# Attention head loop of an eight-core layer kernel: products on block-diagonal keys, and the first half gathered earlier

### Which function is being tuned?

```python
q = Wq @ layernorm(x) + bq[:, None]      # 128 x 256, 16 heads of 8 rows
k = Wk @ ctx + bk[:, None]               # 128 x 256
v = Wv @ ctx + bv[:, None]
dot = einsum('hdt,hds->hts', q, k) / sqrt(8)     # per head 256 x 256
dot = mask * dot - (1 - mask) * 1e6
out = einsum('hts,hds->hdt', softmax(dot) * mask, v)
x = x + out.reshape(128, 256)
x = x + moe(layernorm(x))       # 16 experts of 176, top 4, and a shared one of 704
x = x + attention(layernorm(x), ctx, ctx, mask)
x = x + moe(layernorm(x))       # 32 experts of 96, top 8
```

### What does the change do?

A new tile `k_bd` holds, for each quad, four blocks of 256 columns; block g has the keys of head g in its 32 partitions and zeros elsewhere. So a product over all 128 partitions gives one head's scores. A unit of the loop is now a pair of heads and one half of the rows (one 512-column product for the maxima, two of 256 columns for the exponentials) instead of one head and both halves. ScalarE and VectorE write the blocks of the first two quads directly from the fill; GpSimd copies those of the other two from `k_st`, between clears and its first weight splits. The values follow two steps behind the exponentials instead of four, fewer dummies are issued, and the first half's sums and values are gathered behind the last scores, ahead of the last set of values. The mean of `mem` moves from ahead of the maxima into the loop.

```diff
--- before.py
+++ after.py
-WARM_START, WARM_PROJ, WARM_HEAD, WARM_LATE = 9, (2, 2, 3), (2, 2, 2, 3, 2, 2, 2, 2, 2), 2
+WARM_START, WARM_PROJ, WARM_EARLY, WARM_HEAD = 9, (2, 1, 2), 2, 1
 WARM_NORM, WARM_SPLIT, WARM_COPY, WARM_EXP = (7, 2, 1), 2, 1, 2
-VALUES_LAG = 4
+VALUES_LAG = 2
...
-FILL_AFTER = {1: (2, 3), 4: (4, 5), 8: (6, 7)}
+FILL_AFTER = {0: (2, 3), 3: (4, 5), 7: (6, 7)}
+DIRECT_BLOCKS = 2
+PAIR = 2
...
-V_AFTER = 6
+V_AFTER = 5
-LAST_VALUES = 10
+POOL_AFTER_BLOCKS = (0.5, 1)
...
+        k_bd = sb("k_bd", [P, QUADS, PER, D], F32R)
-        ps_o, ps_by_sum = ps[5][:, 0:D], ps[4][:, 0:D]
+        ps_o, ps_by_sum = ps[2][:, 0:D], ps[4][:, 0:D]
...
+        def unit_of(i):
+
+            c, at = divmod(i, PER)
+            return (c, *divmod(at, PAIR))
+
+        def block_of(c, g):
+
+            return k_bd[g * SLOT:(g + 1) * SLOT, c, g, :]
+
+        def direct_block(c, g):
+
+            r = slice(g * SLOT, (g + 1) * SLOT)
+            return block_of(c, g), ps_fill(2 * c)[r, :], proj[r, AT_CK:AT_CK + 1]
...
+            pool.memset(k_bd[:, 0, :, :].bitcast(F32), 0.0).then_inc(A["cleared"], 1)
...
+            pool.memset(k_bd[:, 1, :, :].bitcast(F32), 0.0).then_inc(A["cleared"], 1)
...
-            for _ in split(pool, "P", pool.tensor_copy):
-                pass
+            low = Splitter(pool, "P", pool.tensor_copy)
+            for c in range(DIRECT_BLOCKS, QUADS):
+                pool.memset(k_bd[:, c, :, :].bitcast(F32), 0.0).then_inc(A["cleared"], 1)
+                pool.wait_ge(A["cleared"], c + 1)
+                pool.wait_ge(A["stacked"], stacked(2 * c))
+                for g in range(PER):
+                    pool.tensor_copy(block_of(c, g), k_st[g * SLOT:(g + 1) * SLOT, c, :]).then_inc(A["blocks_P"], 1)
+                pool.wait_ge(A["blocks_P"], PER * (c - DIRECT_BLOCKS + 1))
+                low.until(POOL_AFTER_BLOCKS[c - DIRECT_BLOCKS])
+                if low.made:
+                    pool.wait_ge(lo_done["P"], low.made)
+            low.until(GROUPS)
...
-            stack(0)
-            stack(1)
+            for c in range(DIRECT_BLOCKS):
+                act.wait_ge(A["cleared"], c + 1)
+                act.wait_ge(A["filled"], 2 * c + 1)
+                for g in (0, 3):
+                    dst, src, const = direct_block(c, g)
+                    act.activation(dst, src, ACT.Identity, bias=const).then_inc(A["blocks_A"], 1)
+                    if g == 0:
+                        stack(2 * c + 1)
...
             def maximum(i):
-                c, g = divmod(i, PER)
-                if c >= 2 and g == 0:
+                c, t, pair = unit_of(i)
+                if c >= 2 and i % PER == 0:
                     dve.wait_ge(A["q2_built"], c - 1)
                 dve.wait_ge(A["s1"], i + 1)
-                dve.tensor_reduce(neg_max[:, c % 2, :, g * SLOT + ROW_MAX], ps[4 + i % 2][:, :].rearrange("p (t s) -> p t s", t=KT),
+                dve.tensor_reduce(neg_max[:, c % 2, t, :].rearrange("p (g n) -> p g n", g=PER)[:, pair * PAIR:(pair + 1) * PAIR, ROW_MAX],
+                                  ps[4 + i % 2][:, :].rearrange("p (g s) -> p g s", g=PAIR),
...
+            def blocks(c):
+
+                dve.wait_ge(A["cleared"], c + 1)
+                dve.wait_ge(A["filled"], 2 * c + 1)
+                for g in (1, 2):
+                    dst, src, const = direct_block(c, g)
+                    dve.tensor_scalar(dst, src, const, None, ALU.add).then_inc(A["blocks_V"], 1)
+
+            blocks(0)
             dve.wait_ge(consts, N_CONSTS)
             for i in range(HEADS):
+                if i == V_AFTER:
+                    link(dve.bn_stats(stats[:, :], mem[:, :]))
+                    link(dve.bn_aggr(mem_mv[:, :], stats[:, :]))
+                    dve.tensor_scalar(mem_c[:, :], mem[:, :], mem_mv[:, 0:1], None, ALU.subtract).then_inc(B["mem_c"], 1)
                 maximum(i)
+                if i == 0:
+                    blocks(1)
...
-            def scores(for_max, for_exp):
-
-
-                steps = [[], []]
-                if for_max is not None:
-                    i = for_max
-                    c, g = divmod(i, PER)
-                    r = slice(g * SLOT, (g + 1) * SLOT)
-                    if g == 0:
-                        pe.wait_ge(A["stacked"], 2 * (c + 1))
-                    if i >= 2:
-                        pe.wait_ge(A["max"], i - 1)
-                    steps[0] = [(ps[4 + i % 2][:, t * D:(t + 1) * D], q_st[r, c, t * P:(t + 1) * P], k_st[r, c, :], "s1")
-                                for t in range(KT)]
-                if for_exp is not None:
-                    i = for_exp
-                    c, g = divmod(i, PER)
-                    r = slice(g * SLOT, (g + 1) * SLOT)
-                    if g == 0:
-                        pe.wait_ge(A["q2_ready"], c + 1)
-                    if 2 <= i < HEADS - 2:
-                        pe.wait_ge(A["exp"], i - 1)
-                    steps[1] = [(ps_exp(i)[:, s * D:(s + 1) * D], k_st[r, c, s * P:(s + 1) * P], q2_st[r, c % 2, :], "s2")
-                                for s in range(KT)]
-                for t in range(KT):
-                    for half in steps:
-                        if half:
-                            o, lhs, rhs, done = half[t]
-                            m = pe.matmul(o, lhs, rhs, start=True, stop=True)
-                            if t == KT - 1:
-                                m.then_inc(A[done], 1)
+            def scores_for_max(i):
+
+                c, t, pair = unit_of(i)
+                if i == 0:
+                    pe.wait_ge(A["blocks_A"], 1)
+                    pe.wait_ge(A["blocks_V"], 1)
+                    pe.wait_ge(A["stacked"], stacked(1))
+                elif i == 1:
+                    pe.wait_ge(A["blocks_A"], 2)
+                    pe.wait_ge(A["blocks_V"], 2)
+                elif i % PER == 0:
+                    pe.wait_ge(A["stacked"], stacked(2 * c + 1))
+                    if c < DIRECT_BLOCKS:
+                        pe.wait_ge(A["blocks_A"], 2 * (c + 1))
+                        pe.wait_ge(A["blocks_V"], 2 * (c + 1))
+                    else:
+                        pe.wait_ge(A["blocks_P"], PER * (c - DIRECT_BLOCKS + 1))
+                if i >= 2:
+                    pe.wait_ge(A["max"], i - 1)
+                pe.matmul(ps[4 + i % 2][:, :], q_st[:, c, t * P:(t + 1) * P], k_bd[:, c, pair * PAIR:(pair + 1) * PAIR, :],
+                          start=True, stop=True).then_inc(A["s1"], 1)
+
+            def scores_for_exp(i):
+
+                c, s, pair = unit_of(i)
+                if i % PER == 0:
+                    pe.wait_ge(A["q2_ready"], c + 1)
+                if 2 <= i < HEADS - 2:
+                    pe.wait_ge(A["exp"], i - 1)
+                for g in range(PAIR):
+                    m = pe.matmul(ps_exp(i)[:, g * D:(g + 1) * D], k_bd[:, c, pair * PAIR + g, s * P:(s + 1) * P], q2_st[:, c % 2, :],
+                                  start=True, stop=True)
+                m.then_inc(A["s2"], 1)
...
-                pe.wait_ge(A["max"], PER * (c + 1))
                 o = ps[2][:, (c % 2) * D:(c % 2 + 1) * D]
+                pe.matmul(o, ident_r[:, :], q_st[:, c, :], start=True, stop=False, skip_group_check=True)
                 for t in range(KT):
-                    ts = slice(t * P, (t + 1) * P)
-                    pe.matmul(o[:, ts], ident_r[:, :], q_st[:, c, ts], start=True, stop=False)
-                    m = pe.matmul(o[:, ts], neg_max[:, c % 2, t, :], ident, start=False, stop=True)
+                    pe.wait_ge(A["max"], PER * c + PAIR * (t + 1))
+                    m = pe.matmul(o[:, t * P:(t + 1) * P], neg_max[:, c % 2, t, :], ident, start=False, stop=(t == KT - 1),
+                                  skip_group_check=True)
...
+                pe.wait_ge(A["exp"], PER * c + PAIR * (s + 1))
-                                  prob[:, (PER * c + g) % PROBS, s * D:(s + 1) * D], start=False,
+                                  pair_of(prob, (PER * c + PAIR * s + g // PAIR) % PROBS, g), start=False,
...
-                new_quad = m >= 0 and m % PER == 0
-                scores(i if i < HEADS else None, m if m >= 0 and not new_quad else None)
+                if i < HEADS:
+                    scores_for_max(i)
+                if m >= 0 and m % PER:
+                    scores_for_exp(m)
...
-                if v < 0:
-                    stay_warm(WARM_HEAD[i], 3)
-                elif v < LAST_VALUES:
-                    if v % 2 == 0:
-                        values(v // PER, v % PER // 2)
-                    if i > MEM_AFTER:
-                        pe.wait_ge(B["memT"], 1)
-                    if i != MEM_AFTER:
-                        stay_warm(WARM_LATE, 0)
-                if new_quad:
-                    scores(None, m)
-            pe.wait_ge(LD["gather"], 16)
-            pe.wait_ge(A["max"], HEADS)
-            for v in range(LAST_VALUES, HEADS, 2):
```

(72 more changed lines are left out.)

### What does the profiler show before the change?

One profiled execution on the slowest core, in us unless ns is written; L12 is line 12 of the kernel. 1 busy time (PEld: TensorE's weight loads), 2 busy tenths in 40 slices (PEclk: granted clock), 3 DMA queues, 4 the chain that ended last, 5 costly groups with the idle time before them and its releaser, 6 DMA issues.

```text
span 119.2 us, 1876 instructions; the slowest of 8 cores (118.7 to 119.2 us)
## 1 busy us (share of the span) xinstructions
PE 112.4 (94%) x612; PEld 78.9 (66%) x612; DVE 75.4 (63%) x197; ACT 70.4 (59%) x127; POOL 33.4 (28%) x41
## 2 busy tenths in 40 slices
PE   6999999999999889999999999996999999999990
PEld 2535466536355548888888899842588888888880
DVE  0564477545799474899986596574828997540401
ACT  4059518183766539949959567678549899132210
POOL 8510920344444000043224042140000499300000
PEclk9999999999999999999999999999999999999999
DMA  3899967999994002810999999999980000000001
GB/s 103 164 302 312 308 160 216 344 366 349 335 352 164 0 3 78 231 43 0 287 231 296 257 316 309 307 333 334 337 334 16 0 0 3 0 5 0 0 0 44
DMA packets 6785, 21.57 MB, mean 181 GB/s; under 512 B 884, under 2 KB 1784, under 8 KB 6776
## 3 DMA queue, kind: packets, MB, share of 16 engines
q1 hardware_dynamic: 6632, 21.32, 57.1%
q10 hardware_dynamic: 144, 0.13, 0.4%
HBM read 21.32 MB, written 0.13 MB: 180 GB/s over the span
## 4 chain that ended last, share of the span: by engine, by line
PE 90%; DVE 5%; issue 1%; ACT 0%; DVEq 0%
PE ps L885 30%; PE ps L906 19%; PE ps L685 13%; PE ps L731 7%; PE ps L895 5%; PE ps L763 4%; PE ps L746 2%; PE ps L699 2%; DVE neg_max L521 1%; PE ps L776 1%; PE ps L852 1%; PE ps L789 1%; PE ps L791 1%; DVE x L638 1%; PE ps L845 1%
## 5 line engine op out<-in xcount | busy, mean ns | idle before, releaser
L289 POOL TENSOR_TENSOR w_lo<-raw,w_hi 128x512 fp32r<-128x512 f32 x19 | 29.0, 1535 | 66.9 <-ACT w_hi L363 65.4
L363 ACT ACTIVATE w_hi<-raw 128x512 fp32r<-128x512 f32 x48 | 27.6, 623 | 0.0
L289 DVE TENSOR_TENSOR w_lo<-raw,w_hi 128x512 fp32r<-128x512 f32 x33 | 25.4, 813 | 3.0 <-ACT w_hi L363 2.8
L906 PE MATMUL ps<-w_down,unitT 128*128 128x256 f32 (+1 forms) x104 | 24.5, 380 | 0.0
L685 PE MATMUL ps<-zeros 128*128 128x512 bf16 x71 | 22.3, 414 | 1.3 <-DVE zeros L535 1.2
L625 DVE SCALAR_TENSOR_TENSOR arena<-arena,rout,ps 128x96 f32<-128x96 f32 (+12 forms) x59 | 15.2, 325 | 11.0 <-ACT arena L444 10.2
L906 PEld LDWEIGHTS ps<-w_down,unitT 128*128 128x128 f32 (+1 forms) x104 | 18.8, 190 | 2.4 <-issue 0.3
L885 PE MATMUL ps<-w_hi,hT_hi 128*128 128x512 f32 (+1 forms) x52 | 17.9, 426 | 0.1
L521 DVE TENSOR_REDUCE neg_max<-ps 128x2 f32<-128x512 f32 x16 | 11.1, 693 | 9.4 <-PE ps L731 9.4
L885 PE MATMUL ps<-w_lo,hT_hi 128*128 128x512 f32 (+1 forms) x52 | 16.1, 391 | 0.0
L885 PE MATMUL ps<-w_hi,hT_lo 128*128 128x512 f32 (+1 forms) x52 | 16.0, 389 | 0.0
(11 more groups left out here) (149 smaller groups left out, 108.2 us busy)
## 6 DMA issues: line engine op xcount, KB each, us to landing
raw<-in_weights SPq DMA_DIRECT2D x26, 512.0 KB, 8.2
w_down<-in_weights SPq DMA_DIRECT2D x13, 512.0 KB, 9.8
late<-in_late SPq DMA_DIRECT2D x1, 242.0 KB, 3.5
gather<-in_gather SPq DMA_DIRECT2D x1, 144.0 KB, 10.7
proj<-in_proj ACTq DMA_DIRECT2D x1, 131.0 KB, 2.8
x<-in_x SPq DMA_DIRECT2D x1, 128.0 KB, 2.6
mem<-in_mem SPq DMA_DIRECT2D x1, 128.0 KB, 2.6
out_x<-x SPq DMA_DIRECT2D x1, 128.0 KB, 1.9
```

The lines of the kernel that those rows point to most:

```text
L289: eng.tensor_tensor(piece("lo", j, p), piece("raw", j, p), piece("hi", j, p).bitcast(F32), ALU.subtract).then_inc(lo_done[who], 1)
L363: high = Splitter(act, "A", lambda o, i: act.activation(o, i, ACT.Copy))
L906: m = pe.matmul(ps_acc, unitT[0:n, j % 2, u], w_down[0:n, j % DOWN_RING, w], start=(j == first and c == 0), stop=(j == last and c == chunk ...
```

### What were the times without the change?

| what | before |
|---|---|
| time, median of 3 runs | 121.13 us (120.97 to 121.28) |
| profiled execution: own time, span | 120.99 us, 119.2 us |
| granted TensorE clock, mean of each core | 0.997 to 1.000 |
| busy: PE, DVE, ACT, POOL | 112.4, 75.4, 70.4, 33.4 us |
| dummy products (L685) | 71, 22.3 us busy |
| DMA rate in 30 to 36, 36 to 40, 40 to 44 us | 345, 100, 2 GB/s |

### What happened to the run time?

Faster: a run takes 2.2% less time than it did.

The changed kernel takes 118.44 us (118.31 to 118.47, 4 runs) against 121.08 us (120.97 to 121.28) for the kernel before on the same chip: 2.64 us less, ratio 0.978 (95% interval 0.976 to 0.980). The profiled execution of the changed kernel took 118.42 us; its slowest core, core 3, has a span of 116.6 us. In the comparisons of the experiments, disturbed runs of the chip are left out on both sides, except for the old kernel with its dummies cut, whose cores lose the clock in every run.

What follows compares the result with a forecast made beforehand. TensorE was taken to end nearly every wait in the changed stage, with VectorE's maxima and ScalarE's exponentials limiting the gain. Terms: -5.1 + 0.8 - 0.9 + 1.1 + 0.5 - 0.7 = -4.3 us, giving 116.8 us, range 114.8 to 118.9.

Steps and rivals of the forecast that it cites:

- The dummies, 5.1 us: Loop and just ahead of it: 19 dummy products fewer on TensorE, 0.27 us each, all on the path, 5.1 us less.
- The keys in blocks: Score products in the loop: block-diagonal keys give no gain, or lose up to 0.05 us per head, 0.8 us.
- its strongest way to be slower: Loop: without dummies TensorE pauses, its clock halves, products double, about 122.5 us; slower by over 0.3% had chance 0.06.
- The tail, 0.9 us: Last score to end of gathering: 3.39 us becomes about 2.5 us, with one set of values left, 0.9 us less.
- The values moved into the loop, 1.1 us: Loop: values moved forward fill TensorE there and cost about 1.1 us.
- The waits: TensorE in the loop: new waits for maxima and exponentials add 0.5 us; two old 0.70 us waits partly vanish, 0.7 less.
- The stages behind only shift: Feed-forward stages behind the loop: they only shift, as their first six groups have landed; no time added.

### Why was the prediction right in direction and 1.6 us off in size?

The main cause of the measured 2.64 us is that TensorE issues 19 dummy products fewer and keeps its clock without them. With the changed products and order but the old dummies back the kernel took 120.66 us, 0.6% less than before instead of 2.2%. The old kernel cannot spare them: with its dummies cut alone, the granted clock fell to half in the loop and it took 127.5 us instead of 121.4. With the new 128-row score products, nearly the old order and the same few dummies, the clock stayed at 1.0 in the loop and it took 116.99 us.

What of the new products holds the clock is not shown. Between the last two runs the height, 32 or 128 rows, is the main difference, but with the old products TensorE also paused longer ahead of the fall (busy 5.23 of the 6 us from 18 to 24 us, against 6.00). With 64 rows in the new order the clock held in the loop too; 32 rows in the new order were not measured.

- **The dummies, 5.1 us, were sized somewhat too high.** On the chain of waits they add up to 8.7 us between the first score product and the end of the gathers before, and to 4.7 us after; ahead of the first score product it is 1.9 and 1.5 us. Together 4.4 us are gone. The 0.27 us for each were read behind 32-row products; behind a 128-row product two dummies take 0.45 us instead of 0.54.
- **The keys in blocks, "no gain, or 0.8 us lost", came out near that.** On the chain the score products grew from 8.15 to 9.25 us. The reason given, that the old pairs overlapped, is in the old trace: products for a maximum and for an exponential start at 18.76 and 18.77 us. What was missed is that the clock does without the dummies only with the new products. The prediction put the clock's fall on the side of the changed kernel, as its strongest way to be slower (122.5 us, without a sum); it was the old products with few dummies that fell in the loop. The height counts in a second way: with the products on 64 rows, all else equal, the clock held, and the kernel took 120.01 us, 1.3% of the time before more than on 128 rows.
- **The tail, 0.9 us, did not come; this step failed.** From the last score to the end of the gathers it took 3.39 us before and 3.38 after. The prediction left one set of values behind the last score; two were left, and the first half's gather stands ahead of the last set. So the copy of 0.39 us on ScalarE behind that set, hidden before, stands alone on the chain. With that gather moved back behind the last values the tail was 2.84 us.
- **The values moved into the loop, 1.1 us, cost half of that,** for the same reason: six sets of 0.57 us stand on the chain ahead of the last score instead of five.
- **The waits** of TensorE for VectorE's maxima (1.4 us) went altogether, 0.7 us were expected. In exchange it waits for ScalarE's copies of the joined queries, 0.39 us each, on the chain twice, where 0.5 us of new waits for maxima and exponentials were expected.
- **"The stages behind only shift" failed.** The first feed-forward product started 3.5 us earlier, but on three of eight cores the clock fell in the second attention, with the same instructions and pauses as on the others, and cost 1.1 us there; the slowest core sets the time. With four more dummies in those pauses all cores stayed at clock 1.0 and it took 117.86 us, so 0.8 us of the gain went here. The fall is not bound to the change. The kernel before has the same pauses there (0.4 and 0.8 us), and in 8 of 13 further runs of it a core has a mean clock of 0.986; where in the kernel those fell was not traced, and in its profiled run none did.
- **The new order was taken as nearly neutral and costs time.** In nearly the old order, with products and dummies of the new kind, the kernel took 116.99 us, a ratio of 0.962 to the kernel before against 0.978. From the first join to the reciprocal sums that is 20.8 us instead of 22.0, so pairs, early values and the early gather together cost some 1.2 us. The 1.9 us between the two ratios hold more: every run of the changed kernel has a core with a mean clock of 0.985, here only two of four do. The longer tail (0.5 us) and the two waits for the joined queries (0.8 us) are about as much as the 1.2 us, but in the old order VectorE sets the end there, so the parts were not taken apart.

In the prediction's own terms the chain until the end of the gathers shows -4.4 + 1.1 + 0 + 0.6 + 0.8 - 1.4 = -3.3 us; by the starts 3.1 us were gained. On top come 0.4 us that nobody foresaw, between the product that spreads the sums and VectorE's multiplication (1.22 us before, 0.82 after; the cause is open, as it stayed 0.82 with the gather's result back in its old bank), and 0.8 us lost to the clock in the second attention: 2.7 us. So terms that missed in opposite directions made up for each other in part, and that the time still lies in the range, 0.5 us below its upper end, owes something to luck. The predicted 4.3 us are about what dummies and full-height products give without the new order (0.038 of 121 us is 4.6 us), which is not what was predicted.

### What carries over to other kernels?

A dummy product can go where the real ones hold the clock without it: read the granted clock by stage before and after, and on every core, since one that falls sets the time. Small products padded with zeros to the full height of the array can be the faster ones between other full-height products: they need no change of the array's shape (0.23 us instead of 0.42 for one of 512 columns here), and with them the dummies could go. When a stage becomes shorter, look at the pauses of the stages behind it, and try each reordering of a large change by itself; here the new order took back some 1.2 of 4.6 us.

### What did the runs show of the hardware?

TensorE's clock: with 32-row products, four per step, and no dummies between them, in the old order, it fell to half at about 24 us on one core and after 30 us on another; with 64-row products in the new order and 128-row products in the new or nearly the old order it stayed at 1.0 in the same stretch. In the 32-row run TensorE also pauses longer for the maxima. The waits of TensorE in the loop (total us, times, longest), first in the kernel before, then with its dummies cut:

```profile
PE ps L731 <- DVE neg_max L521: 0.5, 2, 0.2
```

```profile
PE ps L731 <- DVE neg_max L521: 1.5, 2, 0.8
```

With full-height products in nearly the old order there is no such wait, and TensorE is busy throughout the stretch in which the 32-row run has its first long pause (5.23 of 6 us from 18 to 24 us on core 0, against 6.00). So whether the rows as such or the pauses count is not separated; 32-row products in the new order were not measured. The Trainium skill, page "TensorE: Matmul & The Clock Gate", section "What's actually happening", says that the clock's gate follows how busy the array has been recently; the runs agree, with the dummies of the first eight steps as the plainest case: without them TensorE was busy 3.64 of the 5 us from 9 to 14 us and the clock was 0.84 there and 0.56 in the next 6 us; with them it was busy 4.86 us and the clock 1.00 in both.

Changing the array's shape: on the chain a 64-row product of 512 columns behind full-height dummies took 0.42 us and the two dummies behind it 0.54; a 128-row one took 0.23 and its dummies 0.45. Behind other 64-row products the 64-row one took 0.21. The Trainium skill, page "TensorEngine Tiling (Array Packing)", section "Tiling Modes", says that a change of tiling mode drains the engine; there and back it comes to 0.28 us here.

Which cores have a mean clock of 0.985 changes from run to run of the changed kernel, with the same instructions: 3, 4 and 6, which fell in the second attention in the trace; then 1 and 2; 5; 2 and 7. How busy TensorE was just before does not tell which: 1.12 of the 2 us from 78 to 80 us on core 0, which kept the clock, 1.17 on core 3, which lost it.
